# Tables of the first experts inside the last shared group, a third up bank, a silu table load moved, and a later wait for landed groups

### What does this kernel compute?

```python
x = x + tanh(g_xattn[0]) * attention(layernorm(x), ctx, ctx, ...)
x = x + tanh(g_ffn[0]) * ffn0(layernorm(x), ...)
x = x + tanh(g_xattn[1]) * wkv(layernorm(x), ctx, w, u)
x = x + tanh(g_ffn[1]) * ffn1(layernorm(x), ...)

# ffn0, and ffn1 without biases and the shared term z
idx = top_k(softmax(x @ gate_w.T) + gate_b, K)
h   = silu(x @ W1.T + B1) * (x @ W3.T + B3)      # for each chosen expert
y  += c[:, None] * (h @ W2.T + B2)
z   = silu(x @ ws1.T + bs1) * (x @ ws3.T + bs3) @ ws2.T + bs2
```

### What does the change do?

It does four things. The two tables of the first experts are computed inside the last shared group (g = 7) by VectorE, one step at a time between the hidden products, and TensorE's small product for them stands ahead of that group's down products. The first experts' up products go to three PSUM banks (2, 3, 5) in turn, the silu buffer has three places, and the down products have one bank (4) in place of two. The silu table loads of ScalarE at the start of both expert loops are gone, and one stands at the end of the first experts, ahead of the barrier that ends M. GpSimd's wait for the previous group's sends to land stands in sub-step 5 of a group of the second dispatch, not in sub-step 0.

```diff
--- before.py
+++ after.py
@@ -79,6 +79,8 @@
 SEND0 = MIX0 + 42
 XG = 3
 SL1 = 2
+UP_BANKS = (2, 3, 5)
+DOWN_BANK = 4
 MIX_BANKS = (6, 7)
 
 
@@ -202,7 +204,7 @@
 
         def small(s_, L):
             return dict(ix=s_("h_ix", [P, IX], I32), oh=s_("h_oh", [P, HB, CH1]), mw=s_("h_mw", [P, HB, 2, CH1]),
-                        sum=s_("h_sum", [P, NB, HB, 2]), sg=s_("h_sg", [P, 2, L.H]))
+                        sum=s_("h_sum", [P, NB, HB, 2]), sg=s_("h_sg", [P, 3 if L is L0 else 2, L.H]))
 
         with ExitStack() as st:
             s_ = sb_in(st)
@@ -889,9 +891,9 @@
                 g, n = divmod(j - SEND0, GROUP_STEPS)
                 if not 0 <= g < NG:
                     return
+                if n == 5 and g:
+                    landed(L1, g - 1)
                 if n == 0:
-                    if g:
-                        landed(L1, g - 1)
                     pool.wait_ge(g_slot, NG + g + 1)
                     voids1_landed(pool, g)
                 rows = GT * L1.K
@@ -1126,8 +1128,9 @@
                     logits(L0, g + 2, e_g0)
                 if g and g + 1 < NG:
                     ranks(L0, g + 1)
+                if g == NG - 1:
+                    experts_of_tiles(L0, 1)
                 shared_down(g)
-            experts_of_tiles(L0, 1)
             end_stage(pe, "G0")
 
             def experts(L, w_all):
@@ -1225,9 +1228,9 @@
                     m.then_inc(q["ht_done"], 1)
 
                 def up(i, e):
-                    if i >= 2:
-                        pe.wait_ge(q["h_done"], i - 1)
-                    out_ = ps[:, 2 + i % 2, 0:2 * L0.H]
+                    if i >= 3:
+                        pe.wait_ge(q["h_done"], i - 2)
+                    out_ = ps[:, UP_BANKS[i % 3], 0:2 * L0.H]
                     pe.matmul(out_, b_sel[:].rearrange("p e n -> p (e n)")[:, bass.ds(e * P, P)], b_row[:],
                               start=True, stop=False)
                     for c in range(KC):
@@ -1237,11 +1240,11 @@
                     m.then_inc(q["u_done"], 1)
 
                 def down(i, e):
-                    if i >= 2:
-                        pe.wait_ge(q["y_done"], i - 1)
+                    if i:
+                        pe.wait_ge(q["y_done"], i)
                     for k in range(L0.NC):
                         w = h1 + (1 if k == 0 else 0)
-                        m = pe.matmul(ps[:, 4 + i % 2, 0:D], h_pair[0:w, i % 2, D + k * P:D + (k + 1) * P],
+                        m = pe.matmul(ps[:, DOWN_BANK, 0:D], h_pair[0:w, i % 2, D + k * P:D + (k + 1) * P],
                                       w_all0[0:w, bass.ds(e * L0.W + L0.up0 + k * D, D)],
                                       start=(k == 0), stop=(k == L0.NC - 1))
                     m.then_inc(q["d_done"], 1)
@@ -1519,7 +1522,6 @@
                         if not (first and s < 1):
                             gate(j - 1, (s - 1) % TD)
 
-                act.preload_act_table(ACT.Silu)
                 for b in range(L.tiles // TD):
                     body(b, b == 0)
                 n = L.tiles
@@ -1545,15 +1547,15 @@
 
                 def gate(i):
                     act.wait_ge(q["u_done"], i + 1)
-                    if i >= 2:
-                        act.wait_ge(q["h_done"], i - 1)
-                    act.activation(h_l["a"]["sg"][:, i % 2, :], ps[:, 2 + i % 2, 0:L0.H], ACT.Silu).then_inc(q["s_done"], 1)
+                    if i >= 3:
+                        act.wait_ge(q["h_done"], i - 2)
+                    act.activation(h_l["a"]["sg"][:, i % 3, :], ps[:, UP_BANKS[i % 3], 0:L0.H], ACT.Silu).then_inc(q["s_done"], 1)
 
                 def result(i):
                     result_free(act, L0, i)
                     act.wait_ge(q["ix_ready"], i // HB + 1)
                     act.wait_ge(q["d_done"], i + 1)
-                    act.activation(result_buffer(L0, i), ps[:, 4 + i % 2, 0:D], ACT.Copy,
+                    act.activation(result_buffer(L0, i), ps[:, DOWN_BANK, 0:D], ACT.Copy,
                                    scale=h_l["a"]["sum"][:, i // HB % NB, i % HB, 0:1]).then_inc(q["y_done"], 1)
 
                 def token_in(t):
@@ -1682,6 +1683,7 @@
                         exponentials_of(L1, g)
 
             first_experts()
+            act.preload_act_table(ACT.Silu)
             end_stage(act, "M")
             experts(L1)
             end_stage(act, "H1")
@@ -1986,16 +1988,25 @@
                     dve.drain()
                 dve.tensor_copy(need_w[0:1, 0:n], need).then_inc(need_ready, 1)
 
+            def tiles_after(L, g):
+
+                n = L.tiles
+                acc, end = r_l[L.name]["acc"][:, 0:n], r_l[L.name]["endc"][:, g:g + 1]
+                dve.drain()
+                if g == 0:
+                    dve.tensor_scalar(acc, tile_no[:, 0:n], end, None, ALU.is_ge)
+                else:
+                    dve.scalar_tensor_tensor(acc, tile_no[:, 0:n], end, acc, ALU.is_ge, ALU.add)
+
+            def tiles_counted(L):
+
+                r, n = r_l[L.name], L.tiles
+                dve.drain()
+                dve.tensor_copy(r["acc_h"][:, 0:n], r["acc"][:, 0:n]).then_inc(tiles_done, 1)
+
             def tiles_of_experts(L, nth):
 
                 r, E, n = r_l[L.name], L.E, L.tiles
-                acc = r["acc"][:, 0:n]
-                dve.tensor_scalar(acc, tile_no[:, 0:n], r["endc"][:, 0:1], None, ALU.is_ge)
-                dve.drain()
-                for g in range(1, NG):
-                    dve.scalar_tensor_tensor(acc, tile_no[:, 0:n], r["endc"][:, g:g + 1], acc, ALU.is_ge, ALU.add)
-                    dve.drain()
-                dve.tensor_copy(r["acc_h"][:, 0:n], acc).then_inc(tiles_done, 1)
                 dve.wait_ge(tiles_sum, nth)
                 dve.tensor_scalar(r["fl"][:, 0:n], ps[:, 0, 0:n], 1.0 / E, -(E - 1) / (2.0 * E), ALU.mult, ALU.add)
                 dve.drain()
@@ -2092,8 +2103,16 @@
             normalised_rows(L0, 2)
             dve.wait_ge(shared_in, 16 * 5)
             for g in range(NG):
+                if g == NG - 1:
+                    groups_needed(L0)
                 for q in range(3):
                     shared_gated(g, q)
+                    if g == NG - 1 and q < 2:
+                        for i in range(4 * q, 4 * q + 4):
+                            tiles_after(L0, i)
+                if g == NG - 1:
+                    tiles_counted(L0)
+                    tiles_of_experts(L0, 1)
                 if g + 3 < NG:
                     attended(g + 3)
                 if g + 2 < NG:
@@ -2107,8 +2126,6 @@
                     normalised_rows(L0, g + 3)
                 if g == 4:
                     bias_rows()
-            groups_needed(L0)
-            tiles_of_experts(L0, 1)
             end_stage(dve, "G0")
 
             def met(L, i, h_oh):
@@ -2220,8 +2237,8 @@
                     if i >= 2:
                         dve.wait_ge(q["ht_done"], i - 1)
                     dve.tensor_tensor(h_h0[:, i % 2, :, 0:L0.MH],
-                                      ps[:, 2 + i % 2, L0.H:2 * L0.H].rearrange("p (k n) -> p k n", k=L0.NC),
-                                      h_sg[:, i % 2, :].rearrange("p (k n) -> p k n", k=L0.NC), ALU.mult)\
+                                      ps[:, UP_BANKS[i % 3], L0.H:2 * L0.H].rearrange("p (k n) -> p k n", k=L0.NC),
+                                      h_sg[:, i % 3, :].rearrange("p (k n) -> p k n", k=L0.NC), ALU.mult)\
                        .then_inc(q["h_done"], 1)
 
                 def add_token(t, part):
@@ -2443,6 +2460,9 @@
 
             first_experts()
             groups_needed(L1)
+            for g in range(NG):
+                tiles_after(L1, g)
+            tiles_counted(L1)
             tiles_of_experts(L1, 2)
             end_stage(dve, "M")
             experts()
```

### Where does the old version spend its time?

The page is one execution under the profiler, slowest core; times in us unless marked ns, Lnnn a source line. Parts: engine busy times, 40 slices in busy tenths (PEclk is TensorE's granted clock), DMA queues, the critical chain, the costliest instruction groups (busy, mean ns, idle before and its releaser), DMA issues.

```text
span 1933.9 us, 35510 instructions
## 1 busy us (share of the span) xinstructions
PE 1590.9 (82%) x9290; PEld 1200.3 (62%) x9290; DVE 1076.9 (56%) x3471; ACT 856.8 (44%) x2040; POOL 1038.5 (54%) x1023
## 2 busy tenths in 40 slices
PE   7989995878679999988898988541389999999982
PEld 3466664545447777666575666321379988888871
DVE  4132236566642244675858667776245577776764
ACT  3421222312125557666575756641245554454440
POOL 6050004577773333335676767667766666666652
PEclk9999997889889999999999999665689999999996
DMA  8937655994367587777685654597366688888874
GB/s 295 286 82 176 147 158 179 363 359 163 131 206 286 210 288 251 247 247 249 237 307 199 207 189 161 216 388 269 136 203 189 210 268 275 286 288 267 280 251 160
DMA packets 246482, 450.23 MB, mean 233 GB/s; under 512 B 92976, under 2 KB 175072, under 8 KB 243680
## 3 DMA queue, kind: packets, MB, share of 16 engines
q1 hardware_dynamic: 170736, 243.03, 39.6%
q0 software_dynamic: 47856, 147.81, 20.6%
q10 hardware_dynamic: 27712, 57.28, 9.1%
HBM read 282.46 MB, written 241.80 MB: 271 GB/s over the span
## 4 chain that ended last, share of the span: by engine, by line
PE 44%; DVE 14%; issue 10%; POOL 10%; DMA 9%; DVEq 6%; ACT 3%; SPq 2%; ACTq 0%; POOLq 0%
PE ps L1234 8%; PE ps L976 7%; POOL xs_b L870 6%; PE ps L1244 6%; PE ps L942 4%; PE ps L1152 4%; POOL y_b L904 4%; DMA h_x<-xs_b 3%; PE ps L1086 3%; PE ps L1169 3%; DMA s_b<-y_b 1%; PE ps L1145 1%; PE ps L1216 1%; DMA y_b<-h_y,h_ix 1%; PE ps L1224 1%
## 5 line engine op out<-in xcount | busy, mean ns | idle before, releaser
L904 POOL DMA_INDIRECT y_b<-h_y,h_ix x314 | 317.9, 1012 | 172.2 <-issue 117.9
L904 POOL DMA_INDIRECT y_a<-h_y,h_ix x208 | 208.1, 1001 | 262.9 <-ACT h_y L1556 223.3
L870 POOL DMA_INDIRECT xs_b<-h_x,slot_of x256 | 258.6, 1010 | 98.8 <-issue 78.3
L1234 PE MATMUL ps<-w_all,h_pair 128*128 x832 | 289.9, 472 | 0.0
L1152 PE MATMUL ps<-w_all,h_xT 128*128 x1280 | 268.2, 333 | 0.5 <-ACT h_xT L1499 0.5
L870 POOL DMA_INDIRECT xs_a<-h_x,slot_of x192 | 190.0, 990 | 120.4 <-issue 57.9
L1244 PE MATMUL ps<-w_all,h_pair 89*128 (+1 forms) x832 | 218.9, 385 | 1.7 <-ACT h_pair L1544 1.7
L1152 PEld LDWEIGHTS ps<-w_all,h_xT 128*128 128x128 f32 x1280 | 204.7, 194 | 3.7 <-issue 3.2
L1499 ACT COPY h_xT<-ps 128x256 f32<-128x256 f32 x320 | 119.0, 372 | 193.1 <-PE ps L1145 193.1
L1169 PE MATMUL ps<-w_all,h_hT 96*128 x640 | 196.1, 388 | 4.0 <-DVE h_y L2155 1.4
L1244 PEld LDWEIGHTS ps<-w_all,h_pair 89*128 89x128 f32 (+1 forms) x832 | 160.5, 193 | 58.7 <-issue 4.2
(11 more groups left out here) (281 smaller groups left out, 2745.7 us busy)
## 6 DMA issues: line engine op xcount, KB each, us to landing
xs_b<-void_d SPq DMA_DIRECT2D x40, 1128.0 KB, 7.9
h_x<-xs_b SPq DMA_DIRECT2D x80, 564.0 KB, 5.3
h_c<-y_a ACTq DMA_DIRECT2D x28, 768.0 KB
xs_a<-void_d ACTq DMA_DIRECT2D x16, 1128.0 KB, 13.6
w_all<-in_exp SPq DMA_DIRECT2D x6, 2560.0 KB
h_e<-xs_a SPq DMA_DIRECT2D x26, 564.0 KB, 4.5
h_x<-xs_a SPq DMA_DIRECT2D x26, 564.0 KB, 4.3
h_x<-y_b SPq DMA_DIRECT2D x28, 512.0 KB
```

Of the source, the lines that this page charges most:

```text
L870: pool.indirect_dma_start(xs_d[L.name], bass.IndirectOffsetOnAxis(ap=slot_of[:, g * GT + j, k:k + 1], axis=0), h_x[:, g % q["slots"], j, : ...
L904: pool.indirect_dma_start(y_d[L.name], bass.IndirectOffsetOnAxis(ap=h_l[L.name]["ix"][:, i % IX:i % IX + 1], axis=0), result_buffer(L, i), ...
L1234: m = pe.matmul(out_, h_pair[:, i % 2, c * P:(c + 1) * P], w_all0[:, bass.ds(e * L0.W + c * 2 * L0.H, 2 * L0.H)], start=False, stop=(c == ...
```

### What were the times without the change?

| what | us |
|---|---|
| time, median of 3 runs (1931.71 to 1934.37) | 1932.41 |
| the profiled execution's own time | 1935.69 |
| its span in the profile | 1933.9 |
| TensorE busy, matmul (share of the span) | 1590.9 (82%) |
| VectorE busy | 1076.9 (56%) |
| ScalarE busy | 856.8 (44%) |
| GpSimd busy | 1038.5 (54%) |
| mean granted TensorE clock, share of full | 0.921 |

### What happened to the run time?

The kernel now needs 0.53% less time.

The change took the kernel to 1922.8 us, the median of 20 runs, against 1932.7 us for the kernel before, also of 20 runs. The ratio of the two is 0.9947, with a 95% interval of 0.9937 to 0.9957: about 10 us less. The profiled execution has a span of 1924.4 us, 9.5 us less than that of before.

What follows compares the result with a forecast made beforehand. The prediction took TensorE as nearly full in mid-M and GpSimd's sends as setting the dispatch's end. Terms 0.4 + 10 + 2.9 = 13.3 us gave about 1919 us, range 1904 to 1932 us.

Steps and rivals of the forecast that it cites:

- largest term: Middle of M, the changed banks: 14 us of TensorE's waits vanish, 4 us lost to ScalarE, 10 us net.
- End of G0: Before the first transposes: VectorE ends some 9.5 us sooner, but this becomes a wait for h_e's load; 0.4 us counted.
- The silu table load: End of G0: without the 1.28 us table load the first eviction starts about 0.4 us sooner.
- first step: End of G0: the nine microseconds turn into a wait for h_e's load, issued behind the last x group's store.
- Middle of M: First experts: third up bank takes 14 of TensorE's 42.7 us wait, single down bank loses 4 us; 10 us net.
- Its rival: Single down bank holds TensorE 0.7 us at some 22 heavy ScalarE steps, third bank gains nothing; about 1947 us; slower 0.08.
- Where the waits went: Middle of M: waits hide behind one up and one down product at most, and return at the transposes where VectorE is full.
- Tail of M: End of dispatch, GpSimd's sends: 0.7 us at group 6, which still needs its slots, 2.2 us at the next boundary; 2.9 us.

### Why the prediction came out right

The forecast was 13 us less (1919 us, range 1904 to 1932), and about 10 us less was measured (1922.8 us, ratio 0.9947). The main cause is the third up bank in the first experts, partly paid for with the single down bank. With these banks alone changed, the kernel took 1930.0 us against 1934.0 (ratio 0.9976), and four periods of 24 steps took 327.8 us against 334.5, as they do with the whole change (328.1). The second source is GpSimd's later wait: alone, 2.9 us.

The mechanisms of the forecast held, but its largest term did not: 10 us net were forecast for the banks, and alone they gave 4.6 us (1.9 to 7.2). That the total came nearer to the forecast than this term is in part luck: it holds some 4 us more than the parts measured alone.

- **End of G0: no gain from the tables, as forecast.** The argument was that the first transposes wait for a load that SyncE issues behind the store of the last x group, so that an earlier barrier only becomes a longer wait. In the trace of the change the barrier opened at 554.3 us, about seven microseconds sooner, and TensorE sat idle 13.3 us until that load landed. The tables alone gave a ratio of 1.0006 (0.9992 to 1.0021). With the load issued ahead of the store, and all else as in the change, TensorE started at the barrier, 553.99 us in place of 565.31, and the ratio fell from 0.9947 to 0.9920. The forecast took the store to stay where it was. With the tables alone it came 0.7 us later, since the small product for the tables stands ahead of the last down products; and in the trace of the change those down products also ran at half the clock for a while and took 7.1 us in place of 5.5.
- **The silu table load: forecast 0.4 us, timed by no run alone, and worth nothing next to the tables.** From the start of the first transposes to the first eviction it is 0.75 us with the change (565.31 to 566.06) and was 1.1 us before. But it is 0.7 us as well with the tables alone changed and the load left in its place: the load then runs at the earlier barrier (551.73 us) and is over 9.7 us before the first transposes (562.73 us). The forecast had this wait in its own first step, and still counted the 0.4 us. The Trainium skill ("ScalarE: Activation LUTs", section "What ACT_TABLE_LOAD costs") gives about 1283 ns for the load; this case's trace has the same 1283 ns as a mean.
- **Middle of M: right mechanism, net term too large.** The term was 14 us won by the third up bank, 4 us lost to the single down bank, 10 us net. Alone, the single down bank cost 8.7 us (ratio 1.0045, 1.0030 to 1.0061), twice its term. Both together gave 4.6 us (1.9 to 7.2), so the third bank is worth about 13 us by the difference. The gain was sized well, and the loss was the mis-sized part. The forecast gave no working for its 4 us. Its rival, the way in which the change could have made the kernel slower, put the same loss at 0.7 us in each of some 22 steps, about 15 us, with nothing won by the third bank. The down product does wait for ScalarE's eviction at 24 places in the mixing stretch, 27.9 us in sum and up to 2.3 us at once, but most of this takes the place of waits at the up product. The measured loss lies between the two prices, and the third bank did win.
- **Where the waits went.** As forecast, TensorE's 42.7 us of waits for VectorE at the up product did not all vanish: 20.2 us came back at the transposes of the same step. The 16.0 us of waits for ScalarE at the up product went too. Over the four periods, which are the same work in every kernel, TensorE was idle for 42.6 us before, 44.4 us with the single down bank alone, 32.5 us with the banks changed and 34.9 us with the whole change.
- **Tail of M: right in mechanism and size.** The forecast was 2.9 us, since VectorE's slots become what GpSimd waits for at groups 5 and 6, and only the boundary ahead of group 7 is won in full. With the later wait alone the kernel took 1930.9 us against 1934.0, a ratio of 0.9985, 2.9 us, and in its trace the first send of group 6 came 0.6 us sooner (1318.80 against 1319.43 us), half a microsecond behind its slots, and the 2.47 us idle ahead of group 7 were down to 0.30.

The parts measured alone add up to 6.3 us (4.6 + 2.9 - 1.2), the whole to 10.2 us. Part of the difference is a joint effect that the traces show. With the banks alone, VectorE's slots of group 6 came 2.4 us sooner than before, but GpSimd's first send of that group only 1.1 us sooner, for it still waited for group 5's sends to land (2.44 us idle). With banks, silu load and later wait together, the send followed the slots by half a microsecond (1315.29 against 1314.83 us). So about 1.3 us of what the banks win gets through only with the later wait. These three together gave 9.1 us (ratio 0.9953, 0.9936 to 0.9970), 1.6 us more than banks and wait by themselves. What is left of the difference is within the intervals (about 2.7 us each way for every part), and whether the tables bring or cost anything in the whole stays open.

In the traces they bring nothing behind the first transposes either. VectorE's slots of group 7 come 129.4 us after those of group 4 with the change, and 127.2 us without its tables. Most of it is between groups 4 and 5 (57.2 against 55.6 us), where VectorE waited 3.86 us for one product of TensorE in place of 1.99. That product's 24 matmuls (L1277, ps<-k_a,ident) start at the same distance from the slots of group 4 (39.3 and 39.2 us) and spread over 12.4 against 10.8 us, with a granted clock of 0.50 against 0.68 in the eight microseconds from 36 us behind those slots. The trace of the kernel that also loads its rows early shows the same as the change (57.2 us, 12.4 us, 0.50). Why the clock rises later there stays open.

### What carries over to other kernels?

A barrier that opens sooner is worth nothing if the next stage's first load stands behind an unrelated store in its queue: look up when that load is issued, and move the load first. A buffer added at one product of an in-order pipeline and taken from another has two prices; measure each, since the new wait can be for another engine (here about 13 us won and 8.7 us given back). Compare waits over the same work, not over the same window of the clock: between 580 and 1220 us the single down bank left TensorE's waits near 60 us, and over the same four periods the idle and busy times show its 3.3 us. A wait taken away on one engine is worth only the distance to what that engine would wait for next, and that distance grows when another part of the change brings the next thing forward (1.3 us here).

### What did the runs show of the hardware?

A fall of the granted clock can be there or not behind the same idle time and the same instructions of TensorE. In the trace of the change, TensorE had been idle for 1.92 us ahead of the table product, and its clock was then granted at half for over three microseconds (start:end, us; the clock is the last but two of the numbers):

```profile
543.00:544.00 1.00, 0.00 (x0) 0.00 (x0) 0.51 (x1) 0.46 (x1) 0.84 (x1) 1.00 0.32 122
...
545.00:546.00 1.00, 1.00 (x3) 0.82 (x4) 0.85 (x3) 0.00 (x0) 0.70 (x2) 0.50 0.35 135
...
549.00:550.00 1.00, 1.00 (x6) 0.88 (x5) 0.57 (x1) 0.00 (x0) 0.69 (x2) 1.00 0.40 135
```

That is 1.2 GHz in place of 2.4 GHz. The last 24 down products took 7.14 us there. In the trace of the change with its rows loaded early it was the same, 1.92 us of idle time, a clock of 0.50 from 545 to 548 us, and 7.15 us. With the tables alone, after the same idle time of 1.92 us, they took 5.47 us at the full clock (1.00 from 545 to 550 us). This accounts for 1.7 us of the 3.95 us by which the first transposes of the change are late. It stood in both traces that have the tables and the new banks and not in the one with the tables alone; what makes the difference no run shows.
